# Layer norm and first convolutions of a four-layer sequence, in one block instead of two

## The edit

`l0_conv` has no block of its own any more: it returns four functions, and `l0_norm` calls each at the end of that engine's stream. What the end of the block guaranteed is now said by waits: before the first convolution of each layout TensorE waits for that layout's copies and its Toeplitz matrices, and before each of the first four convolutions for the copy that empties its PSUM bank. The two images lie in `xc` and `sq`, the buffers of the layer norm, and the squares lie in `toep`; `o1c` and `o2r` are allocated ahead of the layer norm.

```diff
-            with ExitStack() as ln:
-                l0_norm(nc, sem, lambda n, s: sb(ln, n, s), d, ident, vec, pad_a, ps, x0,
-                        xrow, xcol, toep, onehot, beta, projblk, const_in, later, band, x_again)
             o1c = sb(l0, "o1c", [P, HEADS, B, W])
             o2r = sb(l0, "o2r", [P, HEADS, B, H])
-            with ExitStack() as cv:
-                l0_conv(nc, sem, lambda n, s: sb(cv, n, s), ident, onehot, ps, xrow, xcol, toep, projblk,
-                        beta, o1c, o2r, rn)
+            with ExitStack() as ln:
+                xc = sb(ln, "xc", [P, PIX])
+                sq = sb(ln, "sq", [P, PIX])
+                after = l0_conv(sem, lambda n, s: sb(ln, n, s), ident, onehot, ps, xrow, xcol, toep, projblk,
+                                beta, o1c, o2r, rn, (xc, sq))
+                l0_norm(nc, sem, lambda n, s: sb(ln, n, s), d, ident, vec, pad_a, ps, x0, xc, sq,
+                        xrow, xcol, toep, onehot, beta, projblk, const_in, later, band, x_again, after)
...
+    def wait_layout(eng, t):
+
+        eng.wait_ge(evac_v, CHUNKS // 2 * (t + 1))
+        eng.wait_ge(evac_s, CHUNKS // 2 * (t + 1))
+        eng.wait_ge(toep_ready, t + 1)
+
+    def wait_bank(eng, g):
+
+        eng.wait_ge(evac_s if g % 2 else evac_v, CHUNKS // 2 + g // 2 + 1)
...
+            conv_gpsimd(pool)
...
+            conv_tensor(pe, wait_layout, wait_bank)
...
+            wait_bias(act)
+            conv_scalar(act)
...
+            conv_vector(dve)
...
-    img = [sb(f"conv_img{t}", [P, H, W]) for t in range(2)]
+    img = [t[:].rearrange("p (h w) -> p h w", w=W) for t in spare]
     biased = sb("biased", [P, 4, BANK])
-    sqs = sb("sqs", [P, HEADS, BANK])
+    sqs = toep[:].rearrange("p t c m -> p (t c m)").rearrange("p (n k) -> p n k", k=BANK)
...
-    with nc.Block() as block:
-        @block.tensor
-        def _(pe):
-            for j in range(JOBS):
-                t, n = divmod(j, HEADS)
+    def on_tensor(pe, wait_layout, wait_bank):
+        for j in range(JOBS):
+            t, n = divmod(j, HEADS)
+            if n == 0:
+                wait_layout(pe, t)
+            if j >= 4:
+                wait_evacuated(pe, j - 4, conv_v, conv_s)
+            else:
+                wait_bank(pe, j)
+            for cp in range(CP):
+                mm = pe.matmul(ps[:, j % 4, 256 * cp:256 * cp + 256], toep[:, t, CP * n + cp, :],
+                               channels(t, n)[:, cp], start=True, stop=True)
+            mm.then_inc(conv_mm, 1)
```

More of the change, by code:

```diff
@@ L144, in turned_view, with l0_norm @@
     return lay[:].rearrange("p n b h -> p (n b h)").rearrange("p (m i) -> p m i", i=32)
-def l0_norm(nc, sem, sb, d, ident, vec, pad_a, ps, x0, xrow, xcol, toep, onehot, beta,
-            projblk, const_in, later, band, x_again):
+def l0_norm(nc, sem, sb, d, ident, vec, pad_a, ps, x0, xc, sq, xrow, xcol, toep, onehot, beta,
+            projblk, const_in, later, band, x_again, after):
     HALVES, PART = 2, 4
@@ L164, in l0_norm @@
     bias_rhs = sb("bias_rhs", [nb, P])
-    xc = sb("xc", [P, PIX])
-    sq = sb("sq", [P, PIX])
     root_first = sb("root_first", [P, 1])
@@ L196, in l0_norm, with wait_bias @@
     FIRST, TABLES, CONSTS = 2, 3, 3
+    conv_tensor, conv_gpsimd, conv_scalar, conv_vector = after
+    def wait_layout(eng, t):
[4 more added lines that the diff above has]
+        eng.wait_ge(evac_s if g % 2 else evac_v, CHUNKS // 2 + g // 2 + 1)
+    def wait_bias(eng):
+        eng.wait_ge(bias_read, 1)
     with nc.Block() as block:
@@ L378, in _, with l0_conv @@
                     dve.tensor_copy(turned_out(lay, g), turned_in(g)).then_inc(evac_v, 1)
-def l0_conv(nc, sem, sb, ident, onehot, ps, xrow, xcol, toep, projblk, beta, o1c, o2r, rn):
-    img = [sb(f"conv_img{t}", [P, H, W]) for t in range(2)]
+            conv_vector(dve)
+def l0_conv(sem, sb, ident, onehot, ps, xrow, xcol, toep, projblk, beta, o1c, o2r, rn, spare):
+    img = [t[:].rearrange("p (h w) -> p h w", w=W) for t in spare]
     biased = sb("biased", [P, 4, BANK])
-    sqs = sb("sqs", [P, HEADS, BANK])
+    sqs = toep[:].rearrange("p t c m -> p (t c m)").rearrange("p (n k) -> p n k", k=BANK)
     sums = sb("norm_sums", [P, BANK])
@@ L439, in wait_evacuated @@
             eng.wait_ge(on_s, (j + 1) // 2)
-    with nc.Block() as block:
-        @block.tensor
-        def _(pe):
-            for j in range(JOBS):
-                t, n = divmod(j, HEADS)
-                if j >= 4:
[L447 to L547, removed]
-                    if i > 0 and g not in ON_POOL:
-                        act_square(i - 1, g)
-            for m in range(HEADS):
-                if m not in ON_POOL:
-                    act_square(3, m)
-            act.wait_ge(nsq_ready, 2)
-            act.activation(root[:], nsq[:].rearrange("p m t k -> p (m t k)"), ACT.Sqrt).then_inc(norm_ready, 1)
-        @block.vector
-        def _(dve):
-            evacuate(dve, dve.tensor_copy, 0, conv_v, turn_v)
-            for i, (dst, _, _, inner) in enumerate(TENSORS):
-                for g in range(CHUNKS):
-                    j = CHUNKS * i + g
-                    strip, late = divmod(g, 2)
-                    block = biased[:, j % 4, :].rearrange("p (a h q) -> p a h q", a=STRIP // 2, h=2) if inner == 0 else \
-                        biased[:, j % 4, :].rearrange("p (a q h) -> p a h q", a=STRIP // 2, h=2)
-                    dve.wait_ge(proj_biased, j + 1)
-                    dve.transpose(dst[:, :, HALF * late:HALF * late + HALF, STRIP * strip:STRIP * strip + STRIP]
-                                  .rearrange("p m b h -> p h b m"), block).then_inc(proj_out, 1)
-            dve.wait_ge(summed, 2 * len(TENSORS))
-            dve.tensor_copy(sums[:], ps[:, SUM_BANK, :]).then_inc(sums_out, 1)
-            dve.wait_ge(nsq_mm, 1)
-            found = ps[:, NORM_BANK, :].rearrange("p (k q r) -> p q k r", k=4, q=4)[:, :, :, 0:8]\
-                .rearrange("p q k (t u) -> p u q t k", u=2)
-            for u in range(2):
-                dve.tensor_scalar(nsq[:, 4 * u:4 * u + 4], found[:, u], L2_EPS_SQ, None, ALU.max).then_inc(nsq_ready, 1)
-            dve.wait_ge(norm_ready, 1)
-            dve.reciprocal(rn[:], root[:]).then_inc(rn_ready, 1)
@@ new lines, in on_tensor, with norm_sums @@
+    def on_tensor(pe, wait_layout, wait_bank):
[11 more added lines that the diff above has]
+            mm.then_inc(conv_mm, 1)
+        for j in range(JOBS):
+            t, g = divmod(j, CHUNKS)
+            if g == 0:
+                wait_evacuated(pe, (t + 1) * HEADS - 1, conv_v, conv_s)
+            if j < 4:
+                wait_evacuated(pe, JOBS - 4 + j, conv_v, conv_s)
+            else:
+                wait_evacuated(pe, j - 4, turn_v, turn_s)
+            for i in range(4):
+                mm = pe.transpose(ps[:, j % 4, P * i:P * i + P], turned_view(lay[t])[:, :, 4 * g + i], ident[:])
+            mm.then_inc(turn_mm, 1)
+        def norm_sums(i, half):
+            heads = range(4 * half, 4 * half + 4)
+            pe.wait_ge(squared_p, len(ON_POOL) * i + sum(m <= heads[-1] for m in ON_POOL))
+            pe.wait_ge(squared_s, (HEADS - len(ON_POOL)) * i + sum(m not in ON_POOL for m in range(heads[-1] + 1)))
+            for m in heads:
+                q = 32 * (m % 4)
+                mm = pe.matmul(ps[q:q + 32, SUM_BANK, :], onehot[:, 2 * TENSORS[i][1] + half, :], sqs[:, m, :],
+                               start=(i == 0 and half == 0), stop=(i == 3 and half == 1))
+            mm.then_inc(summed, 1)
+        for i, (_, _, t, inner) in enumerate(TENSORS):
+            for g in range(CHUNKS):
+                j = CHUNKS * i + g
+                if j < 4:
+                    wait_evacuated(pe, JOBS - 4 + j, turn_v, turn_s)
+                else:
+                    pe.wait_ge(proj_biased, j - 3)
+                if i == 0 and g == 4:
+                    wait_evacuated(pe, JOBS - 1, turn_v, turn_s)
+                strip, late = divmod(g, 2)
+                for cp in range(CP):
+                    for side in range(2):
+                        q = 64 * cp + 32 * side
+                        mm = pe.matmul(ps[q:q + 32, j % 4, :],
+                                       projblk[:, 64 * cp + 32 * late:64 * cp + 32 * late + 32],
+                                       lines(t, inner, strip, side),
+                                       start=True, stop=True)
+                mm.then_inc(proj_mm, 1)
+                if i > 0 and g % 4 == 3:
+                    norm_sums(i - 1, g // 4)
+        for half in range(2):
+            norm_sums(3, half)
+        pe.wait_ge(sums_out, 1)
+        for k in range(4):
+            tr = pe.transpose(ps[:, NORM_BANK, P * k:P * k + P], sums[:, P * k:P * k + P], ident[:])
+        tr.then_inc(nsq_mm, 1)
@@ new lines, in on_gpsimd, with evacuate @@
+    def on_gpsimd(pool):
+        for i in range(len(TENSORS)):
+            pool.wait_ge(proj_out, CHUNKS * (i + 1))
+            for m in ON_POOL:
+                if i > 0:
```

(62 more changed lines are left out.)

## What the kernel has to compute

```python
mu = jnp.mean(x, axis=1, keepdims=True)
var = jnp.var(x, axis=1, keepdims=True)
x1 = (x - mu) / jnp.sqrt(var + EPS_LN) * ln_w[None, :, None, None] + ln_b[None, :, None, None]
out1 = _dwconv(x1, w01, b01) + _dwconv(x1, w11, b11) + _dwconv(x1, w21, b21)   # 1x7, 1x11, 1x21
out2 = _dwconv(x1, w02, b02) + _dwconv(x1, w12, b12) + _dwconv(x1, w22, b22)   # 7x1, 11x1, 21x1
out1 = _proj(out1, proj_w, proj_b)
out2 = _proj(out2, proj_w, proj_b)
...   # two attentions over 64 lines and 8 heads, from l2-normed out1 and out2, projection, residual
```

## Baseline

| | |
|---|---|
| median of three runs | 455.93 us |
| time of the profiled execution | 456.62 us |
| its span | 454.6 us |
| TensorE matmul busy | 389.5 us (86%) |
| VectorE busy | 270.1 us (59%) |
| ScalarE busy | 240.9 us (53%) |
| GpSimd busy | 105.7 us (23%) |
| mean granted TensorE clock | 0.959 of full speed |

### Profiler output for the unedited kernel

One profiled execution on the slowest core, in us unless ns is written; L12 is line 12 of the kernel. 1 busy time (PEld: TensorE's weight loads), 2 busy tenths in 40 slices (PEclk: granted clock), 3 DMA queues, 4 the chain that ended last, 5 costly groups with the idle time before them and its releaser, 6 DMA issues. The chain is left out here.

```text
span 454.6 us, 16078 instructions
## 1 busy us (share of the span) xinstructions
PE 389.5 (86%) x7208; PEld 241.0 (53%) x7208; DVE 270.1 (59%) x451; ACT 240.9 (53%) x302; POOL 105.7 (23%) x132
## 2 busy tenths in 40 slices
PE   4879996887799999798899999969989889999970
PEld 1568932221698893145555555657754555555540
DVE  1783685765498889756743444588546653443444
ACT  2692577656333330334488888822004548888862
POOL 4140002242000000085136233100017412234110
PEclk9998998988699999999999999969999999999995
DMA  8970000000000000000000000000000000000004
GB/s 197 176 280 1 1 2 1 0 1 0 1 3 3 1 4 0 1 2 1 1 4 4 3 4 5 5 1 0 1 0 2 1 1 4 4 4 3 5 4 185
DMA packets 8385, 10.47 MB, mean 23 GB/s; under 512 B 5424, under 2 KB 6913, under 8 KB 8193
## 3 DMA queue, kind: packets, MB, share of 16 engines
q1 hardware_dynamic: 7680, 9.32, 7.7%
q10 hardware_dynamic: 640, 0.17, 0.2%
HBM read 7.37 MB, written 2.11 MB: 21 GB/s over the span
## 5 line engine op out<-in xcount | busy, mean ns | idle before, releaser
L1093 ACT ACTIVATE g_wgt<-ps 128x1024 f32<-128x1024 f32 x128 | 124.1, 1021 | 38.8 <-PE ps L1084 38.8
L1107 PEld LDWEIGHTS ps<-g_wgt,g_xt 128*17 128x17 f32 x4096 | 58.7, 97 | 48.1 <-ACT g_wgt L1093 43.1
L1084 PE MATMUL ps<-g_diag,g_exponents 32*128 32x512 f32 x512 | 73.3, 638 | 9.2 <-ACT g_wgt L1093 5.4
L1107 PE MATMUL ps<-g_wgt,g_xt 128*17 128x64 f32 x4096 | 69.7, 220 | 3.1 <-DVE g_xt L1070 1.9
L1117 DVE STREAM_TRANSPOSE g_swung<-ps 128x512 f32<-128x512 f32 x32 | 22.9, 717 | 80.2 <-PE ps L1107 80.2
L1150 POOL TENSOR_TENSOR g_diag<-g_scl,hot 128x512 f32<-128x512 f32 x32 | 33.2, 1057 | 30.8 <-PE ps L1084 25.4
L489 PE MATMUL ps<-conv_img,projblk 128*32 128x512 f32 x256 | 37.5, 721 | 0.0
L546 ACT ACTIVATE biased<-ps,beta_o 128x512 f32<-128x512 f32 x32 | 26.3, 856 | 13.7 <-PE ps L489 13.7
L1374 PE MATMUL ps<-high,wb 128*128 128x512 f32 x72 | 28.9, 423 | 4.2 <-ACT high L1397 4.2
L1084 PEld LDWEIGHTS ps<-g_diag,g_exponents 32*128 32x128 f32 x512 | 21.1, 183 | 19.3 <-ACT g_wgt L1093 8.1
L993 ACT ACTIVATE g_hid<-ps,vec 128x512 f32<-128x512 f32 x16 | 11.0, 687 | 32.9 <-PE ps L980 32.9
(11 more groups left out here) (159 smaller groups left out, 626.2 us busy)
## 6 DMA issues: line engine op xcount, KB each, us to landing
x<-in_x SPq DMA_DIRECT2D x8, 256.0 KB, 5.9
x<-in_x SPq DMA_DIRECT2D x1, 2048.0 KB, 9.0
out<-pad_a SPq DMA_DIRECT2D x4, 512.0 KB, 3.9
windows<-band SPq DMA_DIRECT2D x4, 256.0 KB, 8.9
c_weight<-in_c_weight SPq DMA_DIRECT2D x1, 576.0 KB, 4.6
spreadsel<-in_spreadsel SPq DMA_DIRECT2D x1, 256.0 KB, 9.0
g_gband<-in_g_gband SPq DMA_DIRECT2D x2, 128.0 KB, 2.9
g_w<-in_g_w SPq DMA_DIRECT2D x2, 128.0 KB, 2.2
```

Of the source, the lines that this page charges most:

```text
L1084: mm = pe.matmul(ps[:, pair(2 * f + g // 2) + g % 2, :], gband[part, t, :], diag[r % 2][h][part].rearrange("p a n -> p (a n)"), start=True ...
L1093: act.activation(wgt[r % 2][h][:, t, parity].rearrange("p u a n -> p (u a n)"), ps[:, pair(n):pair(n) + 2, :].rearrange("p u n -> p (u n)" ...
L1107: mm = pe.matmul(ps[32 * j:32 * j + MX, O_BANK[h], 64 * cb:64 * cb + 64], xt[r + t][:, cb, 2 * j + h, :], wgt[r % 2][h][:, t, parity, :, 4 ...
```

## Measured

New time over old: 0.9888, so faster.

| | before | after |
|---|---|---|
| median | 456.0 us (455.0 to 456.49, 4 executions) | 449.91 us (448.97 to 453.74, 4 executions) |
| profiled execution | 456.62 us | 448.97 us |
| its span | 454.6 us | 447.2 us |
| mean granted clock in it | 0.959 | 0.967 |

The ratio is 0.9888, with a 95% interval of 0.9841 to 0.9935: faster, by about 1.1%. The changed kernel was measured twice more, on two chips: 451.0 us against 454.54 (ratio 0.99, 0.9844 to 0.9955) and 451.26 us against 454.87 (ratio 0.9929, 0.9898 to 0.996). Both quotients of these medians are 0.992. The three intervals overlap; the change gives between 0.7% and 1.1%, and the 6.1 us of the first measurement lie at the upper end. The ratios count fast executions alone and the medians count all: without 6 slow ones of the 48 later executions of the kernel before, its medians are 454.37 and 454.58 us.

What follows compares the result with a forecast made beforehand. TensorE was taken to bound the kernel where the change acts. Removing its pause (2.7 us) and the clock's fall behind it (1.7 us) gave 4.4 us off 455.93: 451.5 us, range 450.2 to 453.6.

Steps and rivals of the forecast that it cites:

- The pause is due to the block's end and can go: Between layer norm's last transposes and first convolution: TensorE's 2.93 us idle exists only through the block's end; removal gains 2.7 us.
- 0.2 us for waits: At the first convolutions: deduction from the 2.9 us gap for waits that remain, such as for PSUM banks being emptied.
- The fall of the clock follows the pause: In the `xrow` convolutions: granted clock of 0.80 follows TensorE's idle time; without it full clock, 1.7 us more, three chances in four.
- The moved buffers change no instruction's size: Buffers given new places: no instruction's size changes, so no term was added to the forecast for them.
- All that follows shifts whole: Behind the convolutions: everything waits on TensorE's results alone, so the whole 4.4 us gain carries to the end.
- The fall is put off rather than removed, and lands longer: Rival, in turns and projections: ten microseconds at half speed add 5 us, leaving 457.7 us; slower by over 0.3%: 0.03.

## Review

### Why the prediction was right, and where it was not

The main cause of the gain is that TensorE no longer waits, between its last transpose of the layer norm and its first convolution, for copies of `xcol` that this convolution does not read: the convolutions start 2.5 us earlier after the first transpose. With TensorE's wait for all of `xcol` put back alone, in the changed kernel, the time was 458.8 us against 451.0 without it, on one chip. A part of that difference is chance: the execution with the wait at a mean clock of 0.964 took 454.46 us, and two without it at 0.965 took 450.64 and 451.36. The granted clock, which fell to 0.50 behind the pause and no longer does, adds 1.7 us up to the first turn (the first transpose of the convolutions' results back into images). What they are worth in the whole is not shown: where idle transposes kept the clock up and the convolutions began as late as before, the whole was no shorter.

- **The pause is due to the block's end and can go: right.** The prediction took 2.9 us less 0.2 us for waits. From the first transpose to the first convolution the kernel took 11.1 us before and 8.6 after, 2.5 us less. This is the whole pause and the short step after it (3.2 us from the last transpose's start to the first convolution, now 0.1) less about 0.5 us by which the transposes became slower. So 2.7 us came close, but the 0.2 us for waits were not what was lost: no wait is left, and the slower transposes took their place.
- **The fall of the clock follows the pause: right.** The prediction gave it three chances in four, and 1.7 us. From the first convolution to the first turn the kernel before took 15.6 us in both profiles, at a granted clock of 0.50 for part of it; the changed one took 13.8 in all three, at 1.00. With 26 idle transposes in the pause the kernel before took 13.9. The Trainium skill, "TensorE: Matmul & The Clock Gate", Part 1, says that the array's clock has two levels, 1.2 and 2.4 GHz, and that which of them is granted depends on how busy TensorE has been recently. By that rule the traces agree: stretches of 2 us inside a fall show 0.50, those outside show 1.00, and what lies between stands at the edges of a fall (0.66, 0.50 and 0.99 in three stretches in a row).
- **The moved buffers change no instruction's size: wrong.** The images and squares of the convolutions had been given new places. Copies of `xrow` out of PSUM take 1,250 ns on VectorE instead of 1,048. With the changed kernel's buffers but the two blocks of before, the time was 457.26 us against 454.54 for the kernel before, and 456.55 against 454.87 in a second set: 0.5 to 0.7% slower by the ratios. So the change is a gain of 5.3 to 6.3 us by running the two stages as one stream per engine (457.26 to 451.0, and 456.55 to 451.26), and a loss of 1.7 to 2.7 us by the places. Up to the first turn the two blocks with these buffers took 27.5 and 27.4 us from the first transpose, and the changed kernel 22.4: 5.1 us, which the whole keeps.
- **All that follows shifts whole: not shown, and missed in two kernels.** 4.3 us are gained at the first turn, close to the 4.4 predicted. Behind it the falls of the clock land elsewhere in each execution: the gain was 6.1 us in the first comparison, 3.5 and 3.6 us in the two others. So part of the agreement is luck. The sum of 451.5 us met the medians of those two (451.0 and 451.26), but on chips where the kernel before took 454.54 and 454.87 us, over 1 us less than the 455.93 that the sum started from. The first median, 449.91 us, is 1.6 us below the sum and 0.3 us below its range (450.2 to 453.6); its ratio of 0.9888, applied to 455.93, gives 450.8, inside the range. The step failed plainly where idle transposes filled the pause: 1.7 us less up to the first turn, no less in the whole (455.22 us against 454.54 for the kernel before; 456.75 against 456.55 for the two blocks with the new places).
- **The fall is put off rather than removed, and lands longer: not borne out, and not settled.** The prediction named it as the way to a slower kernel, at 457.7 us; its own terms, 451.5 and 5 us, add up to 456.5. The changed kernel was faster each time. For the filled pause the rival would give the times measured, and the clock speaks both ways: with the new places the mean granted clock averaged 0.963 with the pause filled and 0.960 without, so what was saved was not lost again, though the times were the same; in the kernel before it averaged 0.961 with the pause filled and 0.960 without, which leaves room for falls that come back. The profiles with a filled pause were from faster executions (453.25 and 454.37 us), and show 76.3 to 76.6 us from the first convolution to the first transpose of the norms, where those with the pause show 78.1 to 81.0 and those of the changed kernel 76.3 to 77.2. What the slower executions did isn't seen. Why removing the pause paid in the whole and filling it did not stays open, apart from the 3 us or so by which the work itself starts earlier.

That most of the gain is the earlier start and not a luckier clock can be read from single executions. At a mean clock of 0.963 to 0.965 the four later executions of the changed kernel took 450.6 to 451.93 us, and the sixteen of the kernel before 452.74 to 455.55, with medians of 454.24 and 454.11 on the two chips: about 3 us more at the same clock.

### What to carry to other kernels

At a block's end look at what the bounding engine waits for: here it stood for 2.9 us while two others finished copies that its next instructions did not read, and up to the next stage the price was the pause plus 1.7 us for a stretch at half clock behind it. Filling such a pause with idle work kept the clock up and did not shorten the whole; starting the next stage earlier did. Waits that name what is read (this layout, this bank) let the streams run on. Buffers that are given new places are a change of their own: time them alone, within the old structure, before their cost or gain is put down to the new one. And count stages from a common event within a trace, since here executions of one kernel differed by up to 5 us at the end while every one agreed to 0.1 us up to the stage that was changed.

### What the runs showed of the hardware

- A pause of TensorE of 2.9 to 3.2 us, between its transposes and its convolutions, was followed within the convolutions by a granted clock of 0.50 to 0.52 over 2 us in all five profiles that had it. Where idle transposes left 0.3 to 0.5 us of the pause, the clock there stayed at 1.00, in two profiles of two.
- The eight profiles without idle transposes all show a fall of the clock somewhere between 66 and 76 us; the two with them show none there. Whether that is more than chance isn't known.
- The same program meets the falls at different places from one execution to the next: in the changed kernel near 22 us in one of three profiles, between 66 and 73 in all, and then at 110 to 118 us in one, at 101 to 115 in another, and at 104 to 109 and again at 111 to 115 in the third. The 29 executions of the kernel before on one chip ran from 451.31 us (mean clock 0.966) to 461.38 (0.948). The Trainium skill, "TensorE: Matmul & The Clock Gate", Part 1, calls the count of slow matmuls run-variable, because the interval in which activity is judged runs free of the kernel; the spread of the places here agrees.
- With only the places of other tiles changed, a strided copy of 128x512 float32 from PSUM into the same tile took 1,250 ns instead of 1,048 on VectorE and 1,215 instead of 1,058 on ScalarE, while the DMA and GpSimd were at work beside it. Which of the moved tiles does it wasn't tried.
